# Order of turns, squares and down projections in a one-core transformer layer

**Trace summary.** One profiled execution on the slowest core, in us unless ns is written; L12 is line 12 of the kernel. 1 busy time (PEld: TensorE's weight loads), 2 busy tenths in 40 slices (PEclk: granted clock), 3 DMA queues, 4 the chain that ended last, 5 costly groups with the idle time before them and its releaser, 6 DMA issues.

```text
span 417.4 us, 7494 instructions
## 1 busy us (share of the span) xinstructions
PE 377.6 (90%) x2866; PEld 151.6 (36%) x2866; DVE 277.4 (66%) x582; ACT 334.2 (80%) x428; POOL 138.5 (33%) x194
## 2 busy tenths in 40 slices
PE   5888877999999998989999899899899799999995
PEld 5566224223222321211222211212133466666664
DVE  5789998996234079994032999995423956666764
ACT  2486895997899889999998999999997466656570
POOL 5830475242220223041400702402003354555450
PEclk9999999999999999999999999999999999999999
DMA  7500011000460001138000102110000000101011
GB/s 171 158 2 0 3 52 52 1 2 0 102 127 26 2 0 39 39 82 147 0 27 2 50 27 75 40 63 2 27 2 25 0 2 2 52 2 51 2 51 55
DMA packets 27947, 16.26 MB, mean 39 GB/s; under 512 B 18561, under 2 KB 25348, under 8 KB 27908
## 3 DMA queue, kind: packets, MB, share of 16 engines
q1 hardware_dynamic: 27456, 15.47, 14.2%
q10 hardware_dynamic: 452, 0.28, 0.2%
HBM read 6.30 MB, written 2.10 MB: 20 GB/s over the span
## 4 chain that ended last, share of the span: by engine, by line
PE 38%; ACT 33%; issue 13%; DVE 9%; POOL 3%; SPq 2%; DMA 1%; ACTq 0%; DVEq 0%
ACT probs L633 32%; PE pp L1302 12%; PE pp L1245 8%; PE pp L1310 6%; PE pp L1224 5%; POOL probs L510 3%; PE pp L1155 3%; PE pp L1095 2%; DMA x<-in_L_attn_x_dram 1%; SPq L383 1%; DVE yden L875 1%; PE pp L1283 1%; PE pp L1265 1%; DVE stacks L1055 1%; PE pp L1123 0%
## 5 line engine op out<-in xcount | busy, mean ns | idle before, releaser
L633 ACT ACTIVATE probs<-pp 128x1024 f32<-128x1024 f32 x272 | 252.4, 1134 | 16.6 <-PE pp L1224 16.5
L1245 PE MATMUL pp<-probs,vst 128*32 128x512 f32 (+3 forms) x1280 | 146.3, 539 | 8.6 <-POOL probs L510 8.5
L510 POOL TENSOR_SCALAR_AFFINE_SELECT probs<-probs 128x256 f32<-128x256 f32 (+1 forms) x112 | 56.5, 522 | 217.3 <-ACT probs L633 215.4
L1224 PE MATMUL pp<-stacks 64*128 64x512 f16 (+3 forms) x640 | 97.7, 351 | 13.9 <-ACT probs L633 4.8
L1224 PEld LDWEIGHTS pp<-stacks 64*128 64x128 f16 x640 | 24.6, 93 | 135.5 <-ACT probs L633 114.1
L539 POOL TENSOR_TENSOR probs<-probs 128x512 f32<-128x512 f32 x27 | 40.9, 1513 | 37.2 <-ACT probs L656 37.2
L1302 PE MATMUL pp<-xh,qkv 128*128 128x512 f16 x128 | 48.5, 379 | 0.0
L1302 PE MATMUL pp<-xl,qkv 128*128 128x512 f16 x128 | 48.5, 379 | 0.0
L1245 PEld LDWEIGHTS pp<-probs,vst 128*32 128x32 f32 x1280 | 27.0, 108 | 54.8 <-issue 37.9
L647 ACT ACTIVATE probs<-pp 128x512 f32<-128x512 f32 x32 | 19.1, 597 | 33.7 <-PE pp L1302 33.5
L1050 DVE TENSOR_TENSOR probs<-probs,pp 128x512 f32<-128x512 f32 x32 | 21.9, 685 | 20.3 <-ACT probs L647 17.4
(11 more groups left out here) (154 smaller groups left out, 372.9 us busy)
## 6 DMA issues: line engine op xcount, KB each, us to landing
x<-in_L_attn_x_dram SPq DMA_DIRECT2D x4, 512.0 KB, 5.1
w<-in_L_ffn_w_gate_up_dram SPq DMA_DIRECT2D x8, 256.0 KB, 2.7
ynum<-yraw SPq DMA_DIRECT2D x16, 128.0 KB, 2.7
yden<-yraw SPq DMA_DIRECT2D x16, 128.0 KB, 2.9
out_dram<-x SPq DMA_DIRECT2D x3, 512.0 KB, 3.0
w<-in_L_ffn_w_proj_dram SPq DMA_DIRECT2D x4, 256.0 KB, 2.7
wqkv<-in_L_attn_Wq_dram SPq DMA_DIRECT2D x1, 256.0 KB, 4.3
wo<-in_L_attn_Wo_dram SPq DMA_DIRECT2D x1, 256.0 KB, 5.4
```

Source lines behind the costliest of these rows:

```text
L510: nc.gpsimd.affine_select(out=d, in_=d, compare_op=ALU.is_ge, fill=0.0, base=0, pattern=[[0, d.shape[1]], [1, BLK]], channel_multiplier=-1 ...
L633: nc.scalar.activation(probs_v[:, n % PRING, 2 * p:2 * p + 2, :], pair(SLOT[("S", n, p)])[:, :, :], ACT.Exp, scale=exp_scale).then_inc(pro ...
L1224: ins = mm(pair(SLOT[u])[:, j, col:col + CH - q0], kst[rows, i, BLK * s:BLK * (s + 1)], qst[rows, c % 2, RATIO // 2 * i + p, q0:CH], start ...
L1245: ins = mm(acc(i)[32 * r:32 * r + 32, q0:CH], vst[:, s, i, :], probs_v[:, n % PRING, bank, col:col + CH - q0], start=s == 0, stop=n == LAS ...
```

**Starting point.**

| what | value |
|---|---|
| median of 3 runs | 420.38 us (420.23 to 421.18) |
| profiled execution: its own time | 419.13 us |
| profiled execution: span | 417.4 us |
| busy: TensorE, ScalarE, VectorE, GpSimd | 377.6, 334.2, 277.4, 138.5 us |
| chain that ended last, by engine | PE 38%, ACT 33%, issue 13%, DVE 9% |
| TensorE busy in 0 to 43 us | 33.97 us |
| TensorE busy in 69 to 318 us | 230.34 us |
| gate/up of a tile (L1302, 8 matmuls) | 1.73 us |
| down projection of a tile (L1310, 8 matmuls) | 0.87 us |
| granted clock, whole span | 0.998 |

**Reference program.**

```python
x  = L0_attn_x                                   # (1, 2048, 256)
xn = _layernorm(x, axis=-1)
# attention
q, k, v = xn @ Wq + bq, xn @ Wk + bk, xn @ Wv + bv
q_r = rope(q / (norm(q) + EPS) * alpha * sqrt(hd));  k_r = rope(k / (norm(k) + EPS))
attn = softmax(causal(q_r @ k_r.T / sqrt(hd)))
a = (attn @ v) @ Wo + bo
# feed-forward, ternary weights in groups of 64
gate, up = split(xn @ quant(w_gate_up).T)
h = silu(gate) * up
f = rms_norm(h) @ quant(w_proj).T
return x + a + f
```

**Patch.** The queries of chunk 1 are turned first, all four blocks at the end of chunk 0, and its keys two steps into chunk 1; ScalarE and VectorE split the queries of chunk 1 ahead of its keys. In the first stage ScalarE's normalisations of blocks 4 and 5 move behind the squares of blocks 2 and 3. The last twelve warm-up transposes go. DLAG becomes 6 and O_TILE 5; the last sum of squares stays at tile 34. `row_maxima` and `row_scores` belong to a branch that is not taken with these inputs.

```diff
-WARM = [36, 24, 12]
+WARM = [36, 24]
-UNITS = [0, 1, 2, 3, 4]
-NT = len(UNITS)
-TURN_IN_0 = {10: 1, 11: 2}
+UNITS = [[0, 1, 2, 3, 4], [1, 2, 3, 4, 0]]
+NT = len(UNITS[0])
+TURN_IN_0 = {11: 4}
...
         if n == last0:
-            plan += [("V", n - 1), ("V", n)] + [("T", 1, k) for k in left_1]
+            plan += [("V", n - 1), ("V", n)]
+        if c == 1 and n == first[c] + 1:
+            plan.append(("T", 1, left_1.pop(0)))
...
-        DLAG = 5
-        O_TILE = 4
+        DLAG = 6
+        O_TILE = 5
...
                 if c:
                     act.wait_ge(turned, NT * c)
+                if c:
+                    nc.scalar.copy(qslot(0, BPC, 1), heads(ra)[:, :, 0:HEADS]).then_inc(high_ready, 1)
                 for j in range(2):
                     ins = nc.scalar.copy(krows(j, 2), heads(ra)[:, :, HEADS:QKH])
                 ins.then_inc(high_ready, 1)
-                nc.scalar.copy(qslot(0, BPC, 1), heads(ra)[:, :, 0:HEADS]).then_inc(high_ready, 1)
+                if c == 0:
+                    nc.scalar.copy(qslot(0, BPC, 1), heads(ra)[:, :, 0:HEADS]).then_inc(high_ready, 1)
...
-                if pb < 2:
+                if pb == 1:
                     normal_pair()
-                    if pb:
-                        normal_pair()
+                    normal_pair()
...
+                    if c == 0:
+                        split_keys()
                     link(nc.vector.tensor_copy(qslot(0, BPC, 0), heads(ra)[:, :, 0:HEADS]))
                     for n in range(BPC):
                         nc.vector.tensor_tensor(qslot(n, n + 1, 2), heads(ra)[:, n:n + 1, 0:HEADS], qslot(n, n + 1, 0),
                                                 ALU.subtract).then_inc(stack_ready, 1)
+                    if c:
+                        split_keys()
...
-                        if c and k == UNITS[-1]:
+                        if c and k == UNITS[1][-1]:
 
                             normalise(0, 0)
...
                 pe.wait_ge(qkv_ready, FIRST_Q)
-                keep_warm(WARM[2])
...
-                        pe.wait_ge(stack_ready, NT * c + k + 1)
-                        pe.wait_ge(high_ready, 2 * c + (2 if k else 1))
+                        pe.wait_ge(stack_ready, NT * c + UNITS[c].index(k) + 1)
+                        pe.wait_ge(high_ready, 2 * c + (1 if (k == 0) == (c == 0) else 2))
...
-                        pe.wait_ge(turned_out, sum(e not in BY_ACT for e in plan if e[0] == "T" and e[1] <= c))
+                        pe.wait_ge(turned_out, sum(t not in BY_ACT for t in plan[:plan.index(e)] if t[0] == "T"))
...
+                            if (c, i, kind, p) == (1, 0, "a", 0):
+                                pe.wait_ge(turned_out, 2 * NT - len(BY_ACT))
...
-                    if n == NCH * NHT + DLAG - 3:
+                    if n == NCH * NHT + 2:
                         sum_squares(NCH - 1)
```

More of the change, by code:

```diff
@@ L60, in attention_plan @@
     steps = [(c, i, kind) for c in range(NCH) for i in range(RATIO) for kind in list(range(BPC * c)) + ["a", "b", "c"]]
-    plan = [("T", 0, k) for k in UNITS] + [("Q", FIRST_Q), ("R", 0)]
+    plan = [("T", 0, k) for k in UNITS[0]] + [("Q", FIRST_Q), ("R", 0)]
     last0 = 3 * RATIO - 1
-    left_1 = list(UNITS)
+    left_1 = list(UNITS[1])
     first = {}
@@ L276, in layer_kernel @@
         t_no = o_no = w_no = 0
-        BY_ACT = [("T", 0, UNITS[j]) for j in (1, 3)]
+        BY_ACT = [("T", 0, UNITS[0][j]) for j in (1, 3)]
         for e in plan:
@@ L616, in _ @@
                 if e in BY_ACT:
-                    act.wait_ge(turned, NT * e[1] + UNITS.index(e[2]) + 1)
+                    act.wait_ge(turned, NT * e[1] + UNITS[e[1]].index(e[2]) + 1)
                     turn_out(nc.scalar.copy, e[1], e[2], pairh(SLOT[e])).then_inc(turned_out_act, 1)
@@ L789, in rope_c, with split_keys @@
                     keys = heads(ra)[:, :, HEADS:QKH]
[L790 to L795, removed]
+                    def split_keys():
+                        for j in range(2):
+                            ins = nc.vector.tensor_copy(krows(j, 0), keys)
+                        link(ins)
+                        for j in range(2):
+                            ins = nc.vector.tensor_tensor(krows(j, 1), keys, krows(j, 0), ALU.subtract)
+                        ins.then_inc(stack_ready, 1)
+                    if c == 0:
+                        split_keys()
                     link(nc.vector.tensor_copy(qslot(0, BPC, 0), heads(ra)[:, :, 0:HEADS]))
@@ L885, in row_maxima @@
                 m, parts = nva[:, 0:4], aparts[:, 0:3]
+                more = 1 if c else 0
+                if c == 1:
+                    dve.wait_ge(rm_turned, BPC + 1)
+                    turn_out(nc.vector.tensor_copy, c, 0, pairh(2)).then_inc(rm_turned_out, 1)
                 with nc.vector.Fori(0, GROUPS) as g:
@@ L915, in row_maxima @@
                 for tb in range(BPC):
-                    dve.wait_ge(rm_turned, BPC * c + tb + 1)
+                    dve.wait_ge(rm_turned, BPC * c + tb + 1 + more)
                     turn_out(nc.vector.tensor_copy, c, tb + 1, pairh(2)).then_inc(rm_turned_out, 1)
@@ L961, in prepare_and_attend @@
                         if e not in BY_ACT:
-                            dve.wait_ge(turned, NT * c + UNITS.index(k) + 1)
+                            dve.wait_ge(turned, NT * c + UNITS[c].index(k) + 1)
                             turn_out(nc.vector.tensor_copy, c, k, pairh(SLOT[e])).then_inc(turned_out, 1)
-                        if c and k == UNITS[-1]:
+                        if c and k == UNITS[1][-1]:
                             normalise(0, 0)
@@ L1129, in row_scores @@
                 base = c * HEADS * BPC
+                if c == 1:
+                    pe.wait_ge(stack_ready, 2 * NT)
+                    pe.wait_ge(high_ready, 4)
+                    turn(c, 0, pairh(2)).then_inc(rm_turned, 1)
+                    pe.wait_ge(rm_turned_out, BPC + 1)
+                more = 1 if c else 0
                 for h, tb in [(h, tb) for h in range(HEADS) for tb in range(BPC)]:
@@ L1141, in row_scores @@
                     if tb:
-                        pe.wait_ge(rm_turned_out, BPC * c + tb)
+                        pe.wait_ge(rm_turned_out, BPC * c + tb + more)
                     turn(c, tb + 1, pairh(2)).then_inc(rm_turned, 1)
-                pe.wait_ge(rm_turned_out, BPC * (c + 1))
+                pe.wait_ge(rm_turned_out, BPC * (c + 1) + more)
             def out_projection(c, dst, tbs):
```

**Effect.** Run time went up by 1.1%.

The changed kernel takes 424.62 us (median of 4 runs, 424.01 to 425.17) against 420.31 us (median of 4 runs of before, 419.07 to 421.18). The ratio is 1.0106, with a 95% interval of 1.0086 to 1.0127: 4.3 us slower. The profiled execution took 425.17 us with a span of 423.3 us; 5.9 us of span lie between the two traces, as the profiled execution of after is the longest of its four and that of before (419.13 us) one of the shortest. Sums from the two traces are therefore somewhat larger than the difference of the medians.

What follows compares the result with a forecast made beforehand. TensorE and ScalarE were taken as nearly full in attention, TensorE alone as pacing the feed-forward stage at 2.60 us a tile. Terms: -2.1 - 0.3 - 1.5 + 5.0 = +1.1 us, 421.4 us; range 418.6 to 423.2 us.

Steps and rivals of the forecast that it cites:

- The stand-still at three chunk ends: Feed-forward stage: gate/up 14 waits for product 12 behind VectorE's final operations, about 1.65 us at three chunk ends, +5.0 us.
- The strongest counter-case: Chunk ends: stall hidden, for instance gate/up 14 not waiting for product 12; -3.9 us, 416.5 us; faster by over 0.2%: 0.24.
- The last output projection: TensorE's 2.14 us wait partly filled by another gate/up tile, one down block fewer before the last sum of squares; -1.5 us.
- The start: First stage: with squares of blocks 2 and 3 first, VectorE goes on at once instead of idling until 22.32; -2.1 us.
- The second chunk: Attention: scores restart about 1.4 us earlier, but the key turn stands between later steps, VectorE's normalisations about 4 us later; net -0.3 us.

**Why the prediction had the direction right and the size wrong.**

The forecast was 421.4 us (+1.1 us), with a range of 418.6 to 423.2 us; measured were 424.62 us against 420.31 us, +4.3 us (ratio 1.0106, 1.0086 to 1.0127), outside the range. (The sum of +1.1 us added to 420.38 us gives 421.5 and not 421.4, which changes nothing.) Tried alone, the parts moved the median by -1.3 us (start), +3.1 us (turns of the second chunk) and +2.5 us (feed-forward stage), against -2.1, -0.3 and +3.5 us in the forecast. Of the 3.2 us that the forecast missed about 3.4 us lie in the second chunk and 0.8 us in the start, less 1.0 us in the feed-forward stage. The direction was right for a reason that the forecast had, the stand-still at the chunk ends, but most of the size came from a wait that it had not priced.

**The main cause of the measured outcome** is that TensorE waits for VectorE at two kinds of place, once for 2.67 us near 100 us and three times for 1.7 us at the chunk ends of the feed-forward stage, and both are made by the order of VectorE's instruction list. Moving VectorE's final additions of a chunk one product later took 5.5 us off the changed kernel (419.13 us); doing one of chunk 0's normalisations ahead of the copy of the key turn took 3.6 us off (421.06 us); both together gave 415.46 us. Without the waits at these two places the change makes the kernel faster, by a ratio of 0.9874 (0.9831 to 0.9916).

**The stand-still at three chunk ends (forecast +5.0 us): right in mechanism, a little small.** The numbers are those of the tiles of the feed-forward stage, eight to a chunk. With the down projection one tile later, the last down block of the first chunk runs behind gate/up 13. VectorE's four final additions wait for it, product 12 stands behind them in VectorE's list, and gate/up 14 waits for product 12. The trace of after has three waits of 1.7 us there. Each costs 1.87 us: 1.70 us of standing still, and 0.17 us because a matmul usually starts that long before the end of the one ahead of it and this one could not. Together that is 5.6 us. The strongest counter-case, that the wait would be hidden, did not happen; with the feed-forward part alone the trace shows the same three waits.

**The last output projection (forecast -1.5 us): right.** The forecast let another gate/up tile fill part of TensorE's wait of 2.14 us, and counted one down block less on the way. In the changed trace gate/up 7 starts 18.55 us after the end of attention's last matmul, before 20.27 us: -1.72 us, of which 0.87 us is the down block that now comes later. A wait of 1.3 us is left, before gate/up 5. With +5.6 us that gives +3.9 us for the stage, and the lag changed alone has the same +3.87 us in its trace; its median moved by 2.5 us (interval 1.6 to 4.0), of which 0.6 us is a shorter end behind the last addition that the forecast did not have and that stays unexplained.

**The start (forecast -2.1 us): the term was mis-sized, -1.3 us.** The forecast took VectorE's earlier start, with ScalarE's squares first, to reach the first scores whole. VectorE did begin 2.1 us earlier. But five of its small operations now fell beside GpSimd's eight normalisations (20.2 to 24.5 us) and took 0.46 to 0.54 us, not 0.25 us, where before only one did (0.83 us): from the reduction's start to the first large product 7.64 us instead of 6.83, and 0.8 us went back. The forecast shifted the old durations, of which most lay behind GpSimd's work. With this part alone the kernel took 419.29 us against 420.63 us. The Trainium skill, "SBUF — State Buffer", section "SBUF: two separate sides", states that VectorE and GpSimd share one port pair, which a GpSimd instruction holds for its whole length, and which a VectorE operation in a two-port mode, or one with two SBUF inputs if the GpSimd instruction reads SBUF, then has to wait for. The traces agree: one GpSimd normalisation takes 0.54 us (4.34 for eight), and four VectorE operations in a row beside it 0.50 to 0.53 us each, while the reduction takes 1.49 us beside GpSimd's work (at 20.23) and without it (at 85.99). Not every small operation was held up: the first, at 21.76, took 0.21 us.

**The second chunk (forecast -0.3 us net): the step that failed, measured +4.0 us in the trace and +3.1 us with this part alone.** The queries of chunk 1 are turned (transposed by TensorE) first, and the turn of its keys comes two attention steps into the chunk, with VectorE's copy of it and then chunk 0's normalisations behind. The first half of the step was right: the restart came earlier and the key turn took part of that back, with 0.8 us left at the first output projection when the turns alone were changed. Its second half was read and not priced. The forecast said that VectorE would begin its normalisations about 4 us later, "close to where its copies are needed", and then entered nothing for it in the sum. The trace has them 4.5 us later (73.69 against 69.16). Before, VectorE came to the addition of the first output projection with 2.70 us to spare; with VectorE 4.5 us late and TensorE 1.0 us early, about 2.8 us are missing (4.5 + 1.0 - 2.7), and 2.67 us were waited, as the scores need the PSUM pair that the addition frees. The slack was in the trace and could have been subtracted. With the turns alone reordered the kernel took 423.25 us against 420.18 us (ratio 1.0073, 1.0042 to 1.0104), with the same wait of 2.67 us.

**What a wait of 2.67 us costs** depended on the clock. Between the starts of the two output projections lay 6.65 us before. With the wait and the granted clock at 1.00 it was 8.84 us (+2.2 us); with the wait and a granted clock of 0.81 over 97 to 104 us, 10.15 us (+3.5 us), as eight value matmuls took 1.94 us instead of 1.07. The clock fell after TensorE had stood, and not every time: it did in the traces of the changed kernel and of the turns alone, but not in that of the kernel with the final additions moved, whose wait is as long. Of that kernel's ten executions four have a mean granted clock of 1.000 over the run and took 417.2 to 418.0 us, and six have 0.991 to 0.996 and took 419.0 to 420.3 us; where in the run it fell is known for the profiled one alone. With the wait taken away it stayed at 1.00 in this stretch. 0.81 is a mean of stretches at the two levels, 2.4 and 1.2 GHz: in the changed kernel's trace the granted clock is 1.00 until 101 us, 0.50 from 102 to 104 us, and 1.00 again from 105 us. The Trainium skill, "TensorE: Matmul & The Clock Gate", section "What's actually happening", says of it that the clock follows how busy the array has been and that it knows these two values; the trace agrees with both, with a fall behind an idle stretch of 2.67 us and 0.50 as its lowest reading.

**What stays open.** The changed kernel's trace shows one more stretch of lower clock, 0.79 and 0.78 in 58 to 62 and 62 to 66 us, behind waits of TensorE of 0.94 us on a mask and 0.83 us on an exponential; the kernel with the final additions moved has the same two waits and 1.00 there. From the first exponential to the first output projection it took 54.2 us, in the kernel with the turns alone 53.2 us. Three other kernels without the twelve transposes had 1.00 there, and one with them had 0.85 in 66 to 73 us, so their removal alone does not bring it about; whether it makes it likelier was not tried. The clock also differs between executions of one kernel (0.985 to 0.998 over the run, and 417.9 to 423.2 us, in 31 executions of the kernel before), and its share in each difference of medians was not separated.

**What to carry to other kernels.**

When an instruction is moved behind something, look not only at the engine that gains but at the in-order list of the engine that serves both: what stands behind the moved entry is late by the same amount, and it costs as soon as the delay exceeds the idle time in front of that engine's next hand-over, a number that the timeline shows in brackets. A lag between two stages of a pipeline is written in more than one place (here the down projection's and that of the additions that empty it), and all of them have to move together. And a duration read from a quiet stretch doesn't hold when the work is moved beside another engine: here 0.25 us became 0.5 us beside GpSimd.

**What the hardware showed that was not expected.**

- Most of VectorE's operations of 80 elements a row took 0.45 to 0.54 us beside GpSimd's normalisations and 0.20 to 0.24 us without, while its reduction of 1,280 elements took 1.49 us in either case. Beside GpSimd's addition over 1,024 elements (2.59 us, 83.02 to 85.61), four VectorE multiplications that took 1.69 us in the trace of before took 4.29 us.
- The same wait of 2.67 us of TensorE came with a granted clock of 0.81 over 97 to 104 us in two executions and of 1.00 in a third, a difference of 1.3 us.
- Each stand-still before a gate/up cost 0.17 us beyond the wait. Its eight matmuls started 0.21 to 0.22 us apart as elsewhere, but each takes 0.38 us and so overlaps the one ahead of it; the first behind a wait has none to overlap. The chain of waits shows this as 1.90 us instead of 1.73 for the group.
- With the down projection a tile later the span ended 2.85 to 3.05 us after VectorE's last addition, in five kernels, against 3.6 to 4.0 us in the three with the old lag. The cause is not known.
